# Routing one tile ahead in a mixture-of-experts stage, with earlier down weights, three partial sums and longer loop bodies

## What was changed

Routing (normalise, transpose, logits, choice, places) of tile s + 1 is spread between the shared experts' chunks of tile s, on each engine. Logits are computed with the gate weights as the stationary operand (16 x 512) and their exponentials transposed back. Mean and variance of two tiles go through one set of Newton steps. Rows and slots have three buffers instead of two. The raw down weights are loaded inside the routing stage, over buffers that are free by then, in four DMAs; ScalarE and VectorE split them at the start of the pair stage, and only the first down product waits for that. There are three sums: the third starts as zeros, written during routing, and the final sum adds it. A loop body has 12 tiles instead of 8. The diff, cut to its core:

```diff
-UNITS = 8
+UNITS = 12
+SUMS = 3
+ROWS = 3
@@ route_stage, sync
+            def start_sums(t):
+                part = slice(t * TILE, (t + 1) * TILE)
+                sp.dma_start(sums[0][part, :], x2[part, :]).then_inc(S["x_copied"], 16)
+                if t == 0:
+                    sp.wait_ge(S["pad_zero"], 1)
+                sp.dma_start(sums[2][part, :].rearrange("(j p) d -> p j d", p=P), pad[:, 0:D].unsqueeze(1).broadcast_to([P, JT, D])).then_inc(S["zeros_in"], 16)
...
+            sp.wait_ge(S["h_ready"], SHARED_CHUNKS * (NT - 1))
+            sp.wait_ge(S["xn_ready"], NT)
+            sp.wait_ge(S["route_step"], NT * ROUTE_STEPS)
+            for t in (NT - 3, NT - 2):
+                sp.wait_ge(S[f"sent{t % ROWS}"], (t // ROWS + 1) * JT * TOP * 16)
+            down_src = w_experts[0:HALF, SHARED_COLS + EXPERTS * UP_COLS:]
+            for n in range(4):
+                part = slice(n * 4 * DOWN_COLS, (n + 1) * 4 * DOWN_COLS)
+                sp.dma_start(raw_down[:, part], down_src[:, part]).then_inc(S["down_raw_in"], 16)
@@ route_stage, tensor
             def logits(t):
+                n = 0
+                for k in range(KD):
+                    for xt, gw in ((xt_hi, gate_hi), (xt_hi, gate_lo), (xt_lo, gate_hi)):
+                        mm = pe.matmul(head_ps[0][0:EXPERTS, :], gw[:, k * EXPERTS:(k + 1) * EXPERTS], xt[t % 2][:, k, :], start=(n == 0), stop=(n == 3 * KD - 1))
+                        n += 1
+                mm.then_inc(S["logit_ready"], 1)
+            def turn_e(t):
+                pe.wait_ge(S["e_ready"], t + 1)
                 for j in range(JT):
-                    n = 0
-                    for k in range(KD):
-                        for xt, gw in ((xt_hi, gate_hi), (xt_hi, gate_lo), (xt_lo, gate_hi)):
-                            mm = pe.matmul(head_ps[0][:, j * EXPERTS:(j + 1) * EXPERTS], xt[t % 2][:, k, j * P:(j + 1) * P],
-                                           gw[:, k * EXPERTS:(k + 1) * EXPERTS], start=(n == 0), stop=(n == 3 * KD - 1))
+                    mm = pe.transpose(head_ps[0][:, j * EXPERTS:(j + 1) * EXPERTS], e_exp[:, j * P:(j + 1) * P], ident[0:EXPERTS, 0:EXPERTS])
...
             turn(0)
             logits(0)
+            turn_e(0)
+            hidden(0)
+            places(0)
             for s in range(NT):
-                u = SHARED_CHUNKS * s
-                hidden(u)
-                places(s)
+                u, r = SHARED_CHUNKS * s, s + 1
                 if s > 0:
-                    down(u - 2)
+                    hidden(u)
+                if r < NT:
+                    turn(r)
...
+                if s > 0:
                     down(u - 1)
                 hidden(u + 1)
...
+                if r < NT:
+                    logits(r)
+                down(u)
+                if r < NT:
+                    turn_e(r)
+                else:
+                    tile_table()
                 hidden(u + 2)
-                if s + 1 < NT:
-                    turn(s + 1)
-                down(u)
-                if s + 1 < NT:
-                    logits(s + 1)
-            tile_table()
-            down(SHARED_CHUNKS * NT - 2)
+                down(u + 1)
+                if r < NT:
+                    places(r)
             down(SHARED_CHUNKS * NT - 1)
@@ pair_stage
-            pe.wait_ge(S["down_lo_done"], EXPERTS - len(BY_POOL))
-            pe.wait_ge(S["down_lo_done_pool"], len(BY_POOL))
@@ pair_stage, tensor, down
+                if isinstance(base, int) and base + u == 0:
+                    pe.wait_ge(S["down_lo_done"], EXPERTS)
@@ pair_stage, scalar
-                act.wait_ge(down_in[e % 4], (e // 4 + 1) * 16)
-                act.activation(down_hi[:, e * DOWN_COLS:(e + 1) * DOWN_COLS], stage[e % 4], ACT.Copy).then_inc(S["down_hi_done"], 1)
+                act.activation(down_hi[:, e * DOWN_COLS:(e + 1) * DOWN_COLS], raw_down[:, e * DOWN_COLS:(e + 1) * DOWN_COLS], ACT.Copy).then_inc(S["down_hi_done"], 1)
@@ pair_stage, gpsimd
-                ring_wait(pool, sent, base, u - 2)
+                ring_wait(pool, sent, base, u - SUMS)
-                pool.indirect_dma_start(sums[u % 2], bass.IndirectOffsetOnAxis(ap=pair_at[:, u % UNITS:u % UNITS + 1], axis=0), y[u % RING], None,
+                pool.indirect_dma_start(sums[u % SUMS], bass.IndirectOffsetOnAxis(ap=pair_at[:, u % UNITS:u % UNITS + 1], axis=0), y[u % RING], None,
@@ combine_stage, vector
-                dve.wait_ge(S[f"halves_in{t}"], 32)
+                dve.wait_ge(S[f"halves_in{t}"], 16 * SUMS)
+                dve.tensor_tensor(halves[1][t][:], halves[1][t][:], halves[2][t][:], ALU.add).then_inc(S["two_added"], 1)
+                dve.wait_ge(S["two_added"], t + 1)
                 dve.tensor_tensor(halves[0][t][:], halves[0][t][:], halves[1][t][:], ALU.add).then_inc(S["out_ready"], 1)
```

More of the change, by code:

```diff
@@ L95, in expert_stage @@
     rows = nc.dram_tensor("pair_rows", (PAD_REGION + P, ROW), F32).ap()
-    sums = [nc.dram_tensor(f"sum{i}", (TOKENS + P, D), F32).ap() for i in range(2)]
+    sums = [nc.dram_tensor(f"sum{i}", (TOKENS + P, D), F32).ap() for i in range(SUMS)]
     with ExitStack() as ctx:
@@ L106, in expert_stage, with route_stage @@
             up_lo = weights.enter_context(nc.sbuf_tensor("up_lo", [P, EXPERTS * UP_COLS], F32R))
-            route_stage(nc, const, ident, consts_in, consts, x2, w_experts, up_hi, up_lo, counts, tile_expert, tile_row, tile_words, rows, sums)
-            pair_stage(nc, const, ident, w_experts, up_hi, up_lo, tile_expert, tile_row, tile_words, rows, sums)
+            with ExitStack() as place:
+                gap = place.enter_context(nc.sbuf_tensor("gap", [P, DOWN_COLS], F32))
+                raw_down = place.enter_context(nc.sbuf_tensor("raw_down", [HALF, EXPERTS * DOWN_COLS], F32))
+            route_stage(nc, const, ident, consts_in, consts, x2, w_experts, up_hi, up_lo, raw_down, counts, tile_expert, tile_row, tile_words, rows, sums)
+            pair_stage(nc, const, ident, raw_down, up_hi, up_lo, tile_expert, tile_row, tile_words, rows, sums)
         combine_stage(nc, sums, out)
-def route_stage(nc, const, ident, consts_in, consts, x2, w_experts, up_hi, up_lo, counts, tile_expert, tile_row, tile_words, rows, sums):
+def route_stage(nc, const, ident, consts_in, consts, x2, w_experts, up_hi, up_lo, raw_down, counts, tile_expert, tile_row, tile_words, rows, sums):
     with ExitStack() as ctx:
@@ L119, in sem @@
             return ctx.enter_context(nc.semaphore(name))
+        pad = sb("pad_row", [P, ROW])
+        gate_hi = sb("gate_hi", [P, KD * EXPERTS], F32R)
+        gate_lo = sb("gate_lo", [P, KD * EXPERTS], F32R)
+        BLOCKS = NT * JT
+        var = sb("var3", [P, BLOCKS])
+        rstd = sb("rstd3", [P, BLOCKS])
+        scratch = sb("scratch3", [P, BLOCKS])
+        shift = sb("shift3", [P, BLOCKS])
+        mean_var = sb("mean_var3", [P, BLOCKS, 2])
+        x_in = [sb(f"x_in3_{i}", [P, JT, D]) for i in range(2)]
@@ new lines, in route_stage @@
+        xt_hi = [sb("xt_hi3_0", [P, KD, TILE], F32R)]
+        xt_lo = [sb("xt_lo3_0", [P, KD, TILE], F32R)]
+        row = {i: sb(f"row{i}", [P, JT, ROW]) for i in ((NT - 2) % ROWS, (NT - 3) % ROWS)}
+        e_exp = sb("e_exp", [EXPERTS, TILE])
+        chosen = sb("chosen", [P, JT * TOP * EXPERTS])
+        placed = sb("placed", [P, JT * TOP * EXPERTS])
+        picked = sb("picked", [P, JT * TOP * EXPERTS])
+        greater = sb("greater", [P, JT * GROUPS * GROUPS])
+        equal = sb("equal", [P, JT * GROUPS * GROUPS])
@@ new lines, in route_stage @@
+        e_neg = sb("e_neg", [P, JT * EXPERTS])
+        score = sb("score", [P, JT * EXPERTS])
+        masked = sb("masked", [P, JT * EXPERTS])
+        place = sb("place", [P, JT * EXPERTS])
+        group_max = sb("group_max", [P, JT * GROUPS])
+        rank = sb("rank", [P, JT * GROUPS])
+        top = sb("top", [P, JT, 8])
+        top_at = sb("top_at", [P, JT, 8], U32)
+        load = sb("load", [P, JT * EXPERTS], BF16)
+        tile_load = sb("tile_load", [P, EXPERTS])
+        weight = sb("weight", [P, JT * TOP])
@@ new lines, in route_stage @@
+        weight_sum = sb("weight_sum", [P, JT])
+        slot_f = sb("slot_f", [P, JT * TOP])
+        stats = sb("stats3", [P, JT, 6])
+        spacer = sb("spacer", [P, 6 * EXPERTS])
+        reach = sb("reach", [P, EXPERTS * EXPERTS])
+        tiles_i = sb("tiles_i", [P, EXPERTS], I32)
+        tiles = sb("tiles", [P, EXPERTS])
+        ends = sb("ends", [P, EXPERTS])
+        z = sb("z", [P, JT, D])
+        row[(NT - 1) % ROWS] = sb("row_last", [P, JT, ROW])
+        xt_hi.append(sb("xt_hi3_1", [P, KD, TILE], F32R))
@@ L129, in route_stage @@
         stage = [sb(f"w_stage{i}", [P, CHUNK_COLS]) for i in range(3)]
[L130 to L135, removed]
         g = [sb(f"g{i}", [P, TILE]) for i in range(2)]
@@ L138, in route_stage @@
         g_lo = [sb(f"g_lo{i}", [P, TILE], F32R) for i in range(2)]
[L139 to L166, removed]
```

(140 more changed lines are left out.)

86 lines of the change are left out of this document (43 added, 43 removed).

## The computation

```python
x = x + attention(layernorm(x));  x = x + cross_attention(layernorm(x), ctx)
xt = layernorm(x)                                  # 4096 tokens x 256
scores = sigmoid(xt @ gate_w.T)                    # 16 experts in 4 groups
masked = scores of the two best groups             # by each group's maximum
w, idx = the 4 best experts of masked              # w /= w.sum()
y = sum over the 4: w * (silu(xt @ W1[e].T) * (xt @ W3[e].T)) @ W2[e].T    # inner size 176
z = (silu(xt @ Ws1.T) * (xt @ Ws3.T)) @ Ws2.T      # shared experts, inner size 352
out = x + y + z
```

## Where the time went without the edit

| | us |
|---|---|
| median of 3 runs | 2038.22 (2034.58 to 2040.79) |
| profiled execution | 2047.06, its span 2045.2 |
| PE busy in the span | 1644.0 (80%) |
| DVE busy | 1460.6 (71%) |
| ACT busy | 1118.0 (55%) |
| POOL busy | 1123.0 (55%) |

### Its profile

The page is one execution under the profiler, slowest core; times in us unless marked ns, Lnnn a source line. Parts: engine busy times, 40 slices in busy tenths (PEclk is TensorE's granted clock), DMA queues, the critical chain, the costliest instruction groups (busy, mean ns, idle before and its releaser), DMA issues. The chain is left out here.

```text
span 2045.2 us, 51133 instructions
## 1 busy us (share of the span) xinstructions
PE 1644.0 (80%) x15230; PEld 1308.0 (64%) x15294; DVE 1460.6 (71%) x5379; ACT 1118.0 (55%) x3148; POOL 1123.0 (55%) x1701
## 2 busy tenths in 40 slices
PE   6688888888789858888888888837787649999990
PEld 4576766767667745555555555526666549998990
DVE  2679898888988847777777777717656447777772
ACT  2576766666667626666666767622232245555550
POOL 0556656566566525666666666624454436666661
PEclk9899999999999968999999999957777769999995
DMA  6100001101000010000000000042333447777767
GB/s 171 41 12 12 32 12 44 32 12 33 30 25 22 22 50 17 29 31 31 31 27 25 31 31 31 26 162 91 121 131 121 150 113 115 117 114 117 115 107 264
DMA packets 104847, 137.74 MB, mean 67 GB/s; under 512 B 12432, under 2 KB 91152, under 8 KB 104432
## 3 DMA queue, kind: packets, MB, share of 16 engines
q1 hardware_dynamic: 74496, 85.16, 13.9%
q0 software_dynamic: 28416, 40.46, 10.8%
q10 hardware_dynamic: 1808, 10.49, 1.3%
HBM read 76.28 MB, written 63.98 MB: 69 GB/s over the span
## 5 line engine op out<-in xcount | busy, mean ns | idle before, releaser
L1951 POOL TENSOR_SCALAR_AFFINE_SELECT probs<-probs 128x254 f32<-128x254 f32 (+1 forms) x1024 | 326.2, 355 | 235.8 <-ACT probs L1909 233.5
L2017 DVE CUSTOM_DVE_ANT_0 banded<-s_q,band_sb 128x192 f32<-128x192 f32 x1024 | 304.7, 353 | 127.4 <-PE s_q L1795 127.3
L815 POOL DMA_INDIRECT sum<-ring,pair_at x144 | 224.6, 1560 | 124.4 <-issue 55.9
L1447 ACT ACTIVATE prob<-s_ps,shift 128x64 f32<-128x64 f32 x512 | 153.0, 325 | 205.8 <-DVE shift L1541 205.8
L1909 ACT ACTIVATE probs<-s_k 128x384 f32<-128x384 f32 x512 | 223.1, 488 | 67.5 <-PE s_k L1800 59.1
L438 POOL DMA_INDIRECT pair_rows<-row,slot x128 | 126.6, 989 | 126.5 <-DVE slot L529 89.8
L1466 POOL TENSOR_TENSOR prob_n<-prob,row_sum 128x512 f32<-128x512 f32 x64 | 69.1, 1080 | 206.9 <-DVE row_sum L1546 206.9
L1795 PE MATMUL s_q<-qk 32*128 32x192 f32 x1024 | 123.5, 318 | 67.4 <-DVE q L2023 49.2
L1795 PEld LDWEIGHTS s_q<-qk 32*128 32x128 f32 x1024 | 80.4, 190 | 137.9 <-DVE row_max L2017 84.6
L1373 PE MATMUL u_ps<-prob_t,kv_tok 64*64 64x64 f32 x2048 | 89.7, 228 | 64.9 <-issue 37.8
L1905 ACT ACTIVATE qk<-qk_ps,one_row_sb 128x512 fp32r<-128x512 f32 x128 | 88.0, 688 | 94.1 <-PE qk_ps L1757 93.7
(11 more groups left out here) (273 smaller groups left out, 5455.8 us busy)
## 6 DMA issues: line engine op xcount, KB each, us to landing
ring<-pair_rows SPq DMA_DIRECT2D x144, 132.5 KB
x_in<-x SPq DMA_DIRECT2D x16, 512.0 KB, 4.8
w_stage<-w_experts SPq DMA_DIRECT2D x16, 352.0 KB, 3.3
x_res<-x SPq DMA_DIRECT2D x8, 512.0 KB, 3.8
x<-x_sb SPq DMA_DIRECT2D x8, 512.0 KB, 2.9
xn<-xn_sb SPq DMA_DIRECT2D x8, 512.0 KB, 2.9
res<-x SPq DMA_DIRECT2D x32, 128.0 KB, 2.0
enc<-ctx_in SPq DMA_DIRECT2D x32, 128.0 KB, 2.4
```

The costliest lines, as they stand in the source:

```text
L815: pool.indirect_dma_start(sums[u % 2], bass.IndirectOffsetOnAxis(ap=pair_at[:, u % UNITS:u % UNITS + 1], axis=0), y[u % RING], None, compu ...
L1447: last = act.activation(prob[u % 2][:, c], s_ps[:, c], ACT.Exp, scale=ATT_SCALE, bias=shift[u % 2][:, b:b + 1], accum_out=row_sum[u % 2][: ...
L1951: last = pool.affine_select(part, part, [[0, 2], [step, count]], ALU.is_ge, zero, base=least, channel_multiplier=-step)
L2017: last = dve.tensor_tensor_reduce(banded[h % 2][:, c], s_ps[h % 2][:, c], mask_in[:, c], scale=1.0, scalar=MASKED, op0=ALU.add, op1=ALU.ma ...
```

## On the chip

The kernel now needs 2.8% less time.

The changed kernel takes 1978.8 us (median of 4 runs, 1976.93 to 1980.88) against 2036.4 us for the kernel before, run beside it (median of 4, 2027.59 to 2040.79); the ratio is 0.9723, 95% interval 0.9687 to 0.9758. The profiled execution spans 1978.2 us, against 2045.2 us.

A forecast was written before the change was run, and what follows sets the result against it. The prediction took routing's order of waits as limiting, with no engine full and sends as its floor. From 2038 us, 50 off routing, 13 off the seam, 7 off the tiles and 14 added by the final sum gave 1982 us, range 1950 to 2015.

The forecast's parts named there:

- 50 us off routing: Routing with the shared experts, 260 us: falls from 32.5 to 25 to 26 us a tile, about 50 us less.
- 13 off the seam: The 29.38 us before the first expert rows: down weights loaded earlier, about 13 us less.
- 7 off the tiles: The experts' 144 tiles: fewer body seams and three sums give 7 us back.
- 14 on the final sum: Final sum: reading a third 4.2 MB at 286 GB/s adds about 14 us, hidden by nothing.
- the wide logits: Routing: logits go from 24 small matmuls to 6 wide ones, listed beside the overlap of waits; no separate size.
- The order makes routing long: Routing: no engine is full; PE stands at logits, gates and places that DVE owes it, and its clock falls.
- TensorE's waits would overlap: Routing: running a tile ahead lets PE's waits for logits, gates and places overlap; no separate size.
- 25 to 26 us a tile: Routing time expected per tile, since the chain of waits stays and the first tile's routing is still alone.
- the floor that the sends set: Routing: 16 sends a tile at 0.99 us plus about 0.3 us of issue, 20.6 us.
- ScalarE's sixteen copies of down weights: Seam: sixteen copies at 0.685 us, 11 us, remain ahead of the first expert rows.
- the longer bodies: Experts' tiles: fewer seams, together with three sums, give 7 us of about 30 us in seams and send waits.

## Looking back

### Why the prediction was right, and where its steps missed

The forecast was 1982 us, from 50 us off routing, 13 off the seam before the experts' tiles, 7 off the tiles and 14 on the final sum. Measured were 1978.8 us against 2036.4. That the total came out so near is luck, because misses of both signs cancel: the steps measured -35.9, -5.9, -5.3 and +6.0 us, so routing, seam and tiles gave 23 us less than forecast, while the final sum cost 8 us less and 12.5 us came from a place that the forecast did not price.

**The main cause is the order of routing.** Before, the next tile's transpose, logits, exponentials and choice stood one behind the other at the end of a tile, and VectorE could not choose experts until that tile's logits, their exponentials and all work queued ahead of them were done: it stood 42.7 us for the exponentials in eight tiles. In the new order these steps are spread between the shared experts' chunks, and other work fills that time. With the new order kept but the old logits and the old Newton steps put back, that wait is 6.0 us, and routing takes 234.11 us against 259.83: 25.7 of the 35.9 us. (This still holds the third row buffer and the copy in parts, which were not taken out of it.) The paired Newton steps bring another 7.7 us (234.11 to 226.45), the wide logits the last 2.6 us (226.45 to 223.89).

**"The order makes routing long" was right; that TensorE's waits would overlap was not.** The forecast saw TensorE standing for what VectorE owes it and its clock falling, and counted on these waits to overlap. TensorE's idle time fell by 2.8 us of 65 only: it waits for the gates' low parts as long as before (28.8 and 27.3 us) and longer for the counts of the choice (7.8 and 17.6 us). It is VectorE's idle time that follows the stretch:

| what runs (us) | routing | VectorE idle | TensorE idle | TensorE busy | mean clock |
|---|---|---|---|---|---|
| kernel before | 259.8 | 98.6 | 65.0 | 194.9 | 0.75 |
| old order, wide logits | 245.9 | 84.5 | 73.4 | 172.5 | 0.79 |
| new order, old logits, old Newton steps | 234.1 | 74.9 | 56.2 | 177.9 | 0.78 |
| new order, old logits | 226.5 | 73.3 | 55.9 | 170.6 | 0.82 |
| the change | 223.9 | 71.3 | 62.1 | 161.8 | 0.83 |

The same 909 matmuls took 194.87 us at a mean granted clock of 0.75 in the old order and 170.55 us at 0.82 in the new one. A higher clock alone does not explain the order: from the second row to the third TensorE is busy 5.4 us longer at a clock no higher, and routing is 11.8 us shorter. How much of the other gains the clock carries was not separated. That holds for the Newton steps too: 6.1 us less VectorE work went with 7.7 us less routing, but TensorE was also busy 7.4 us less, at 0.82 for 0.78.

**25 to 26 us a tile was too low: it is 28.0 us.** That step took the floor that the sends set (16 for each tile, 0.99 us each and about 0.3 us between them, 20.6 us) and added little. But VectorE still waits 43.4 us for the shared experts' tanh, TensorE 27.3 us for the gates' low parts and 17.6 us for the counts. The chain between three engines was shortened, not removed. This is the term that was most off, by 14 us.

**The wide logits were counted as a gain of their own.** They are one where they lie in the chain: alone in the old order they took 13.9 us off routing and brought the kernel to 2023.36 us against 2035.02 (ratio 0.9945, 0.9925 to 0.9966). In the new order 2.6 us of routing are left of it, and the kernel with the old logits put back takes 1979.7 us against 1978.8.

**The start of routing was not in the sum.** Between the last cross matmul and the first transpose lay 25.8 us, now 13.3. Two edits share in it: ScalarE now normalises the first tile before it splits the first weights, and the residual's 4.2 MB are copied in eight parts. With the copy made again by one DMA at the start, the kernel took 1989.47 us, 10.7 us more: the first transpose was as early, but ScalarE stood 7.10 us for the first weights, and the first shared product came 31.07 us after the last cross matmul, against 21.25 us with the change and 34.30 us before. So the copy had held up the weights that the first products need. The forecast had a row for the 25.82 us that TensorE stood before its first transpose, and took routing to begin there.

**The seam gave 5.9 us, not 13.** The seam is the time from the last shared product to the first expert product. The forecast took 11 us of ScalarE's sixteen copies of down weights to remain of 29.38 us; that leaves 18 us and not 13, and for the 5 us between it gives no row. It left out VectorE's sixteen subtractions behind the copies, all on one engine now. The expert rows came 14.8 us sooner, but VectorE was busy with the down weights for 12.57 us, and the split of the first rows queued behind it: the first product came 11.09 us after the rows, against 2.15 before.

**The tiles gave 5.3 us for 7, and the longer bodies gave nothing without the third sum.** In the kernel before, the tiles late in a loop body already repeat every 2.12 us with two sums; the seams between bodies make it 18.45 us for 8 tiles, 2.31 us a tile. With the change but two sums, bodies of 8 took 337.41 us in all and bodies of 12 took 340.28: the sends into two sums then back up late in a body, to 2.29 us a tile, and eat what the fewer seams save. With three sums and bodies of 12 it is 330.06 us, 27.27 us for 12 tiles, 2.27 us a tile. So the third sum is worth 10.2 us with bodies of 12; with bodies of 8 it was not tried.

**The final sum cost 6.0 us, not 14.** The forecast divided the third sum's 4.2 MB by 286 GB/s, a mean over a window that holds the waits at both ends. While the transfers run the rate is higher. A window inside the final sum, after:

```profile
1940.00:1970.00 30.00, 0.00 (x0) 0.00 (x0) 18.98 (x16) 0.00 (x0) 0.00 (x0) 0.50 1.03 413
```

At 413 GB/s the third sum takes 10.2 us. The Trainium skill, "Perfetto Trace Analysis", section "Roofline", bounds a core that runs alone by its 16 DMA engines at about 435 GB/s together; the trace agrees, at 413 GB/s with the engines full. So 4 us were won elsewhere, ahead of the first read. The timelines show the last send and the first read, before and after:

```profile
2006.42 1.56 POOL L815 DMA_INDIRECT sum<-ring,pair_at  x1 [0.67 <-issue]
2011.80 4.28 SPq L891 DMA_DIRECT2D half<-sum  x8
```

```profile
1928.60 1.56 POOL L877 DMA_INDIRECT sum<-ring,pair_at  x1 [0.30 <-issue]
1934.47 0.33 SPq L954 DMA_DIRECT2D half<-sum  x1
```

From the last expert product the first read starts after 2011.80 - 1999.34 = 12.5 us before and 1934.47 - 1926.33 = 8.1 us after. With two sums in the changed kernel it is 12.5 us again: with three sums the last send starts 2.3 us after the last product, where before it started 7.1 us after it, behind sends that had waited for earlier ones to land.

### What to carry to other kernels

In a chain over several engines, look for the engine whose idle time shrinks with each edit, not for the one that is busiest: here a wait row of VectorE (42.7 us for exponentials) pointed at the 25.7 us of the new order, and TensorE's 75% busy share did not. Two edits that shorten the same wait are not to be added up; price the second one behind the first (the wide logits: 13.9 us alone, 2.6 us in the new order). The reverse occurs too: longer bodies gained nothing without the third sum. For a transfer put on the end of the path use the rate while transfers run, and for work moved to a seam count every engine's queue up to the first product, not only the engine that was last before.

### What the runs showed of the hardware that was not expected

An instruction of VectorE's Newton steps takes 162 to 168 ns on 4 columns, and 166 to 167 ns on 8 columns. The groups of the routing stretch, before and after:

```profile
L69 DVE SCALAR_TENSOR_TENSOR scratch<-rstd,var 128x4 f32<-128x4 f32 x24 | 4.0, 168 | 0.8
L70 DVE TENSOR_TENSOR scratch<-scratch,rstd 128x4 f32<-128x4 f32 x24 | 3.9, 162 | 0.8
```

```profile
L72 DVE SCALAR_TENSOR_TENSOR scratch<-rstd,var 128x8 f32<-128x8 f32 x9 | 1.5, 167 | 0.3
L73 DVE TENSOR_TENSOR scratch<-scratch,rstd 128x8 f32<-128x8 f32 x9 | 1.5, 166 | 0.3
```

The second tile rides free, so pairing halves the cost of these instructions for the tiles that are paired. The Trainium skill, "VectorE: DVE Perf Modes", section "The TRN2 errata — SBUF-src ops pay a fixed extra latency per instruction", says that VectorE's operations on operands in SBUF run slower than specified by a cost that is fixed for each instruction; the trace agrees in so far as twice the columns add at most 4 ns to 162.

An indirect DMA that adds 128 rows into a sum lands 3.8 us after its issue (median, before and after). Two sums by turns do not hold tiles that repeat every 2.12 us as long as a seam comes every 8 tiles. With a seam only every 12 tiles they do: 2.29 us between tiles late in a body, and 340.28 us for all 144 against 330.06 with three sums.

One DMA that copies 4.2 MB within HBM delayed loads issued at the same time on another queue: ScalarE stood 16.36 us for the first weights before the change. In the changed kernel it found them there when it had normalised the first tile; with the single copy put back it stood 7.10 us for them, and the first shared product came 9.8 us later.
